# Tiles of the normed input made by ScalarE beside the histogram, and edge weights of the attention gather kept in PSUM

### What does this kernel compute?

```python
x = X (6250, 256); edge_index = [src, dst] (100000 edges, in order of dst)
xn = layernorm(x)
# L0 gnn (twice): agg = segment_sum(relu(h[src]), dst); relu((h + agg) @ w1 + b1) @ w2 + b2
x = x + gnn(xn) + linear_attention_with_layernormed_k_v(xn)
x = x + layernorm(x) @ fw.T + fb
xn = layernorm(x)
# L1 gnn (the attention gather, "gat"):
h = xn @ W;  el = h @ Wl.T;  er = h @ Wr.T            # (6250, 64), 4 heads
e = exp(leaky_relu(el[src] + er[dst], 0.2))
w = e / max(segment_sum(e, src), 1e-12)[src]
out = elu(stack([segment_sum(w[:, q] * h[dst], src) for q in range(4)]) + b)
x = x + out + rms_linear_attention_block(xn)
x = x + top2_of_8_experts(layernorm(x))               # gamma, beta, gelu, 256-512-256
return x
```

### What was edited?

The loads of X are issued by ScalarE's queue at its start and no longer by SyncE's queue behind the small loads. In `begin` the statistics come before the histogram; ScalarE makes xn and relu(xn) straight from X by scale and bias, then ACC in a loop of its own; the transposes stand between the histogram's products in TensorE's order; the old places of the statistics and transposes are removed (left out below). In `gat` the exponentials are written twice, to a PSUM bank that VectorE's products read and to M; the banks for sums go from four to three.

```diff
@@ -218,13 +218,6 @@
                 load(m.kbp[lo:lo + 64, :], m.kb.rearrange("(p a) -> p a", a=1))
                 load(m.vgr[:, lo:lo + 64], row_to_all(m.vg))
                 load(m.vbr[:, lo:lo + 64], row_to_all(m.vb))
-            whole = (TILES - 1) * P
-            for g in range(4):
-                sp.dma_start(m.X[:, g * 12 * D:(g + 1) * 12 * D].rearrange("p (i d) -> p i d", d=D),
-                             m.x[g * 12 * P:(g + 1) * 12 * P, :].rearrange("(i p) d -> p i d", p=P)).then_inc(x_in, 16)
-            sp.wait_ge(x_clear, 1)
-            sp.dma_start(m.X[0:TAIL, (TILES - 1) * D:TILES * D], m.x[whole:N, :]).then_inc(x_in, 16)
-            sp.wait_ge(x_in, 80)
             sp.wait_ge(pads, 1)
             sp.dma_start(m.edges[0][E:EDGE_ROOM].rearrange("(a b) -> a b", a=1), pad_dst[:, :]).then_inc(pads_out, 16)
             sp.dma_start(m.edges[1].rearrange("(p c) -> p c", p=P), none[:, :]).then_inc(pads_out, 16)
@@ -232,6 +225,7 @@
                          none[:, 0:RUNS * RUN // P]).then_inc(pads_out, 16)
             sp.wait_ge(pads_out, 48)
             sp.wait_ge(loaded, count[0])
+            sp.wait_ge(x_in, 80)
 
         @block.gpsimd
         def _(pool):
@@ -283,6 +277,12 @@
 
         @block.scalar
         def _(act):
+            whole = (TILES - 1) * P
+            for g in range(4):
+                act.dma_start(m.X[:, g * 12 * D:(g + 1) * 12 * D].rearrange("p (i d) -> p i d", d=D),
+                             m.x[g * 12 * P:(g + 1) * 12 * P, :].rearrange("(i p) d -> p i d", p=P)).then_inc(x_in, 16)
+            act.wait_ge(x_clear, 1)
+            act.dma_start(m.X[0:TAIL, (TILES - 1) * D:TILES * D], m.x[whole:N, :]).then_inc(x_in, 16)
             act.wait_ge(consts, 1)
             nc.scalar.copy(m.tri_bf[:, :], m.tri[:, :])
             nc.scalar.copy(m.ident_bf[:, :], m.ident[:, :])
@@ -815,7 +815,7 @@
 def stage_begin(nc, m):
 
     with Stage(nc, "begin") as st:
-        CHUNKS, RING3, KEEP = COLS // CH, 3, 4
+        CHUNKS, RING3, KEEP = COLS // CH, 3, 6
         key = st.sb("key", [LANES, COLS])
         base = st.sb("base", [P, CH, TILES])
         off_i, bin_f = st.sb("off_i", [P, SC], I32), st.sb("bin_f", [P, SC])
@@ -830,7 +830,8 @@
         rank_i = st.sb("rank_i", [LANES, COLS], I32)
         wrong, bin_f2 = st.sb("wrong", [LANES, 4]), st.sb("bin_f2", [P, SC])
         parts = st.sb("parts", [P, TILES, 6])
-        va, vb = st.sb("va", [P, TILES]), st.sb("vb", [P, TILES])
+        va, vb, shift = (st.sb(n, [P, TILES]) for n in ("va", "vb", "shift"))
+        scaled = st.sem("scaled")
         xn, rx, xt = (st.sb(n, [P, w, D]) for n, w in (("xn", KEEP), ("rx", 2), ("xt", 2)))
         hist, tr = st.ps("hist"), [st.ps(f"tr{k}") for k in range(4)]
@@ -856,6 +857,26 @@
             v.drain()
             nc.vector.tensor_copy(key[:, :], key_i)
             v.drain()
+            for i in range(TILES):
+                nc.vector.bn_stats(parts[:, i, :], m.X[:, i * D:(i + 1) * D])
+            v.drain()
+            f = lambda k: parts[:, :, k]
+            nc.vector.tensor_tensor(va[:, :], f(1), f(4), ALU.add)
+            nc.vector.tensor_tensor(vb[:, :], f(1), f(4), ALU.subtract)
+            nc.vector.tensor_tensor(m.rms_out[:, :], f(2), f(5), ALU.add)
+            v.drain()
+            nc.vector.tensor_scalar(m.mean[:, :], va[:, :], 0.5, None, ALU.mult)
+            nc.vector.scalar_tensor_tensor(out=vb[:, :], in0=vb[:, :], scalar=0.25, in1=vb[:, :], op0=ALU.mult, op1=ALU.mult)
+            v.drain()
+            nc.vector.scalar_tensor_tensor(out=vb[:, :], in0=m.rms_out[:, :], scalar=1.0 / D, in1=vb[:, :], op0=ALU.mult, op1=ALU.add)
+            v.drain()
+            nc.vector.tensor_scalar(va[:, :], vb[:, :], 1e-5, None, ALU.add)
+            v.drain().then_inc(var_done, 1)
+            v.wait_ge(root_done, 1)
+            nc.vector.reciprocal(m.rstd[:, :], m.rms_out[:, :])
+            v.drain()
+            nc.vector.scalar_tensor_tensor(out=shift[:, :], in0=m.mean[:, :], scalar=-1.0, in1=m.rstd[:, :], op0=ALU.mult,
+                                           op1=ALU.mult).then_inc(scaled, 1)
             for c in range(CHUNKS):
                 if c >= RING3:
                     v.wait_ge(hot_used, c - RING3 + 1)
...
@@ -928,19 +934,6 @@
             v.drain()
             nc.vector.tensor_copy(nbr[:, :, :], part[:, :, :])
             v.drain().then_inc(slots_ready, 1)
-
-            v.wait_ge(root_done, 1)
-            nc.vector.reciprocal(m.rstd[:, :], m.rms_out[:, :])
-            v.drain()
-            for i in range(TILES):
-                x, k = m.X[:, i * D:(i + 1) * D], i % KEEP
-                if i >= KEEP:
-                    v.wait_ge(xn_turned, i - KEEP + 1)
-                    v.wait_ge(rx_made, i - KEEP + 1)
-                nc.vector.tensor_scalar(xn[:, k, :], x, m.mean[:, i:i + 1], m.rstd[:, i:i + 1],
-                                        ALU.subtract, ALU.mult).then_inc(xn_made, 1)
-                nc.vector.tensor_scalar(m.ACC[:, i * AW:i * AW + D], x, m.mean[:, i:i + 1], m.rstd[:, i:i + 1],
-                                        ALU.subtract, ALU.mult)
 
             v.wait_ge(slots_turned, 1)
             for k, t in enumerate((m.LOC, m.GI)):
@@ -965,14 +958,26 @@
                 return nc.tensor.matmul(hist[:, 0:CT], m.ones_bf[0:LANES, :], m.zeros_bf[0:LANES, 0:CT], start=start,
                                         stop=not start, skip_group_check=True)
 
+            def turn(i):
+                pe.wait_ge(xn_made, i + 1)
+                if i >= 2:
+                    pe.wait_ge(xt_made, i - 1)
+                for c in range(2):
+                    last = nc.tensor.transpose(pt[i % 2][:, c * P:c * P + P], xn[:, i % KEEP, c * P:c * P + P], m.ident[:, :])
+                last.then_inc(xn_turned, 1)
+
             edge_of_sum(True)
             for c in range(CHUNKS):
                 pe.wait_ge(hot_made, c + 1)
                 nc.tensor.matmul(hist[:, 0:CT], m.ones_bf[0:LANES, :], flat(oh[c % RING3]), start=False, stop=False,
                                  skip_group_check=True).then_inc(hot_used, 1)
+                if c % 2 == 1:
+                    turn(c // 2)
             edge_of_sum(False).then_inc(hist_done, 1)
             pe.wait_ge(wrong_made, 1)
             nc.tensor.matmul(hist[:, CT:CT + 1], m.ones[0:LANES, :], wrong[:, 3:4], start=True, stop=True).then_inc(wrong_sum, 1)
+            for i in range(CHUNKS // 2, TILES):
+                turn(i)
             ordered.pe_order(pe)
             pe.wait_ge(known, 1)
             with pe.If(pe.value_load(m.unsorted[0:1, 0:1], min_val=0, max_val=1) != 0):
...
 
         @block.scalar
         def _(act):
             act.wait_ge(var_done, 1)
             nc.scalar.activation(m.rms_out[:, :], va[:, :], ACT.Sqrt).then_inc(root_done, 1)
+            act.wait_ge(scaled, 1)
+            for i in range(TILES + 2):
+                if i < TILES:
+                    x, k = m.X[:, i * D:(i + 1) * D], i % KEEP
+                    if i >= KEEP:
+                        act.wait_ge(xn_turned, i - KEEP + 1)
+                    nc.scalar.activation(xn[:, k, :], x, ACT.Identity, scale=m.rstd[:, i:i + 1],
+                                         bias=shift[:, i:i + 1]).then_inc(xn_made, 1)
+                    if i >= 2:
+                        act.wait_ge(out_rx[i % 2], i // 2 * 16)
+                    nc.scalar.activation(rx[:, i % 2, :], x, ACT.Relu, scale=m.rstd[:, i:i + 1],
+                                         bias=shift[:, i:i + 1]).then_inc(rx_made, 1)
+                if i >= 2:
+                    j = i - 2
+                    act.wait_ge(xn_turned, j + 1)
+                    if j >= 2:
+                        act.wait_ge(out_xt[j % 2], j // 2 * 16)
+                    nc.scalar.copy(xt[:, j % 2, :], pt[j % 2][:, 0:D]).then_inc(xt_made, 1)
             for i in range(TILES):
-                act.wait_ge(xn_made, i + 1)
-                if i >= 2:
-                    act.wait_ge(out_rx[i % 2], i // 2 * 16)
-                nc.scalar.activation(rx[:, i % 2, :], xn[:, i % KEEP, :], ACT.Relu).then_inc(rx_made, 1)
-                act.wait_ge(xn_turned, i + 1)
-                if i >= 2:
-                    act.wait_ge(out_xt[i % 2], i // 2 * 16)
-                nc.scalar.copy(xt[:, i % 2, :], pt[i % 2][:, 0:D]).then_inc(xt_made, 1)
+                nc.scalar.activation(m.ACC[:, i * AW:i * AW + D], m.X[:, i * D:(i + 1) * D], ACT.Identity, scale=m.rstd[:, i:i + 1],
+                                     bias=shift[:, i:i + 1])
 
         @block.sync
         def _(sp):
             sp.dma_start(m.edges[0][0:E].rearrange("(p c) -> p c", p=LANES), m.packed[:, :]).then_inc(as_is, 16)
             sp.wait_ge(as_is, 16)
+            for i in range(TILES + 2):
+                if i < TILES:
+                    sp.wait_ge(rx_made, i + 1)
+                    sp.dma_start(m.relu_xn_table[i * P:(i + 1) * P, :], rx[:, i % 2, :]).then_inc(out_rx[i % 2], 16)
```

(27 more changed lines are left out.)

### Where does the old version spend its time?

The page is one execution under the profiler, slowest core; times in us unless marked ns, Lnnn a source line. Parts: engine busy times, 40 slices in busy tenths (PEclk is TensorE's granted clock), DMA queues, the critical chain, the costliest instruction groups (busy, mean ns, idle before and its releaser), DMA issues. The chain is left out here.

```text
span 4519.3 us, 62899 instructions
## 1 busy us (share of the span) xinstructions
PE 3230.3 (71%) x14543; PEld 2390.6 (53%) x14544; DVE 3020.6 (67%) x7441; ACT 2114.3 (47%) x4996; POOL 2731.8 (60%) x2846
## 2 busy tenths in 40 slices
PE   4367777777766667777776947777777774599993
PEld 1155555555544545555555935565655553466662
DVE  5677777777766777777776437777777777644444
ACT  0334444434433334444443437777777775632220
POOL 0177776667647776777774657777777771034441
PEclk6588888888887888888888968888898886599996
DMA  2434433333323333333332211111111122311115
GB/s 90 132 110 115 118 114 108 109 109 113 109 83 108 110 102 98 110 110 110 109 110 70 70 44 35 34 35 34 35 34 34 35 30 23 143 44 60 60 61 191
DMA packets 233964, 378.40 MB, mean 84 GB/s; under 512 B 72570, under 2 KB 157027, under 8 KB 233404
## 3 DMA queue, kind: packets, MB, share of 16 engines
q0 software_dynamic: 120320, 278.00, 23.9%
q1 hardware_dynamic: 106896, 90.66, 6.3%
q10 hardware_dynamic: 6444, 6.40, 0.4%
HBM read 318.43 MB, written 56.42 MB: 83 GB/s over the span
## 5 line engine op out<-in xcount | busy, mean ns | idle before, releaser
L1482 PE MATMUL conv_ps<-conv_msg,conv_S 128*128 128x256 f32 x3328 | 1071.4, 471 | 406.5 <-DVE ACC L1492 313.3
L1482 PEld LDWEIGHTS conv_ps<-conv_msg,conv_S 128*128 128x128 f32 x3328 | 736.7, 235 | 652.8 <-DVE ACC L1492 317.0
L1458 POOL DMA_INDIRECT conv_msg<-relu_xn_table,GI x832 | 790.1, 950 | 384.2 <-issue 248.6
L1458 POOL DMA_INDIRECT conv_msg<-conv_table,GI x832 | 796.3, 957 | 327.5 <-issue 249.3
L2326 POOL DMA_INDIRECT gat_msg<-attn_table,GI x832 | 827.0, 994 | 266.6 <-issue 253.4
L1492 DVE TENSOR_TENSOR ACC<-ACC,conv_ps 128x256 f32 x1664 | 701.9, 422 | 414.7 <-issue 246.2
L1467 ACT ACTIVATE conv_S<-iota_row,LOC 128x128 f32<-128x128 f32 x1664 | 507.4, 388 | 541.2 <-PE conv_ps L1482 531.9
L2383 PE MATMUL gat_ps<-gat_M,gat_S 128*128 128x260 f32 x1664 | 508.4, 459 | 101.7 <-DVE gat_M L2484 96.7
L2383 PEld LDWEIGHTS gat_ps<-gat_M,gat_S 128*128 128x128 f32 x1664 | 366.3, 229 | 182.9 <-DVE gat_M L2484 112.2
L2441 DVE TENSOR_TENSOR ACC<-ACC,gat_ps 128x260 f32 x832 | 350.0, 421 | 33.4 <-PE gat_ps L2383 9.6
L1513 ACT COPY conv_hs<-ACC 128x256 f32 x98 | 39.6, 404 | 593.6 <-DVE ACC L1492 593.6
(11 more groups left out here) (549 smaller groups left out, 5770.1 us busy)
## 6 DMA issues: line engine op xcount, KB each, us to landing
conv_msg<-relu_xn_table,GI POOLq DMA_INDIRECT x832, 2.8
conv_msg<-conv_table,GI POOLq DMA_INDIRECT x832, 2.8
gat_msg<-attn_table,GI POOLq DMA_INDIRECT x832, 2.5
combine_y<-answers SPq DMA_DIRECT2D x24, 512.0 KB
relu_xn_table<-begin_rx SPq DMA_DIRECT2D x49, 128.0 KB, 1.7
xnT<-begin_xt SPq DMA_DIRECT2D x49, 128.0 KB, 1.8
conv_kv_xt<-xnT SPq DMA_DIRECT2D x49, 128.0 KB
conv_table<-conv_a SPq DMA_DIRECT2D x49, 128.0 KB
```

Source lines behind the costliest of these rows:

```text
L1458: pool.indirect_dma_start(self.msg[:, h * RING + k, :], None, table, bass.IndirectOffsetOnAxis(ap=self.m.GI[:, t:t + 1], axis=0)).then_inc ...
L1482: self.nc.tensor.matmul(self.ps[k % self.NB][:, 0:D], self.S[:, r % 2, k, :], self.msg[:, r % self.DEEP * RING + k, :], start=True, stop=T ...
```

### How long did it take before?

| what | value |
|---|---|
| time, median of 3 runs | 4508.43 us (4506.62 to 4516.53) |
| profiled execution | 4520.99 us |
| its span in the profile | 4519.3 us |
| PE (TensorE matmul) busy | 3230.3 us, 71% |
| DVE (VectorE) busy | 3020.6 us, 67% |
| ACT (ScalarE) busy | 2114.3 us, 47% |
| POOL (GpSimd) busy | 2731.8 us, 60% |
| stage `load` | 0 to 47.1 us |
| stage `begin` | 47.1 to about 208 us |
| gathers of `gat` | 2665.6 to 3746 us |

### Did it help?

The kernel now needs 1.6% less time.

The changed kernel took 4439.83 us (median of 4 runs, 4438.14 to 4441.51), the kernel before beside it 4511.25 us (4506.62 to 4516.53). The ratio is 0.9837 with a 95% interval of 0.9824 to 0.9849: faster by 1.6%, or 71.4 us. The forecast was 4438 us.

A forecast was written before the change was run, and what follows sets the result against it. The prediction took the opening's serial chain and GpSimd's attention gathers to set the time: 4508 - 11 (loads) - 35 (opening stage) - 24 (attention) = 4438 us, range 4408 to 4470 us.

The forecast's parts named there:

- a gain of 11 us: Opening loads: X issued from the start by ScalarE's queue lets the stage end near 36 us, not 47; -11 us.
- 35 us forecast: Opening stage: tiles made by ScalarE beside histogram and tables take the 61 us tile loop off the chain; net about -35 us.
- 11 where 10 was said: Opening stage: statistics no longer hidden behind the gather of slots add back about 10 us.
- 5 where 6 was said: Histogram: transposes between its products in TensorE's order add roughly 6 us, 40 tiles at about 1.3 us against 46.4 us.
- The term mis-sized: Opening stage: slot turning, copies and stage end, formerly hidden in the tile loop, add back 10 us.
- ScalarE's share: Opening stage: ScalarE makes the tiles beside histogram and tables; its ACC pass, 49 times 0.45 us, ends before the slot tables.
- 24 us forecast: Attention gather: weights in PSUM return most of 39 us on 832 GpSimd gathers; after deductions, -24 us.
- the deduction for the chain of work on ScalarE: Attention gather: second exponential, wait for products and three banks make two rounds cost about 20.3 us, against 20.8 before.
- the strongest way to a slower kernel: Attention gather: single weights bank locks ScalarE to VectorE's products; two rounds take 23 us, total about 4577 us; slower 0.04.
- The step that failed: Opening loads: small loads still done at 24.8 us, then 8 us of transposes and copies, with X issued from the start.

### Why the time was right though one of three steps was wrong

The forecast was 4438 us and 4439.83 us (4438.14 to 4441.51) were measured, against 4511.25 us before. That the number came within 2 us is luck. Two errors cancelled: a gain of 11 us that didn't come, and two gains that were put 10 to 16 us too low together.

**Main cause.** Two parts made the time. With the opening stage of before put back the kernel took 4479.73 us, 39.9 us more, and the kernel before with the new opening stage alone took 4470.37 us, 40.7 us less: the gain is that of tiles made beside histogram and tables. With only VectorE's products in the attention stage reading their weights from SBUF again it took 4474.53 us, 34.7 us more: with the weights in PSUM the gathers beside the products no longer stretch.

**The opening stage: mechanism right, 35 us forecast, 40 measured.** The forecast took the tile loop from the chain and added statistics, a slower histogram and the work at the end that the loop had hidden. In the traces the statistics add 18.7 us (51.4 to 70.1) and the gather and slot work, rid of them, gives 7.6 back (22.7 to 15.1 us), so 11 where 10 was said; the histogram, held to the tiles' pace of 1.25 us for 40 of them (1.3 was said), takes 51.2 us instead of 46.3, 5 where 6 was said. The term mis-sized is the end of the stage, from where the slots' numbers are made to the barrier: it was 63.5 us with loop, copies and barrier and is 6.5 now, 57 us less, where the forecast took 61 off and put 10 back. ScalarE's share stayed in the shadow: with scale and bias an activation of 128x256 takes 607 to 618 ns, but they start 0.5 us apart, and its ACC pass ends 9 us before the stage.

**The attention stage: right in its cause, too low in size, 24 us forecast, 29 to 35 measured.** The forecast was that GpSimd sets the pace and that its gathers are stretched when VectorE's products have both inputs in SBUF; 832 gathers went from 994 to 949 ns, and with the operand alone put back to 993. The stage is 35 us shorter in the trace, 1044.4 us where it took 1079.4. By the medians it is worth 34.7 us with the operand put back and 29.0 us with the whole stage put back (4468.85 us). What was mis-sized is the deduction for the chain of work on ScalarE, which was said to hold two rounds of gathers at 20.3 us and so to leave 24 of the 39 us that the gathers could give back. First to last gather take 1044.4 us, which for 831 steps is 20.1 us for 16 of them, GpSimd's own pace of 949 ns and 0.3 us between. Who waited for whom in the changed kernel (us in total, times, longest):

```profile
ACT gat_weights L2384 <- DVE gat_M L2500: 148.8, 57, 4.5
...
DVE ACC L2457 <- PE gat_ps L2399: 101.1, 53, 6.6
...
POOL gat_msg L2339 <- DVE gat_M L2500: 4.3, 7, 0.9
```

The new wait is real: ScalarE stands 148.8 us for the products, and VectorE waits 101.1 us for sums. But the gathers run up to four rounds ahead, and GpSimd waited for products only 4.3 us. So the strongest way to a slower kernel, two rounds at 23 us, didn't come.

The Trainium skill, SBUF — State Buffer, Who interferes with whom, says that a VectorE instruction with two SBUF inputs contends with a GpSimd instruction that reads SBUF. The traces agree, for a gather that takes its indices from a table in SBUF (GI): one that starts 0.16 us into such a product took 1.35 us, and 0.94 us with the second input in PSUM.

**The loads: wrong, 11 us forecast, nothing measured.** The step that failed kept the small loads at 24.8 us while X moved beside them. The work that needs them started at 39.29 us: from 2 to 24.8 us the DMA share was 0.57 before and is 1.09 now, ScalarE's queue took 30 us to issue what SyncE's had issued in 15, and single issues of small loads took up to 3.67 us (2.06 before). The 8 to 9 us of transposes and copies stand behind the small loads, so the stage ended at 48.75 us instead of 47.1. With X on SyncE's queue again and the rest changed the kernel took 4436.15 us (4435.38 to 4441.3), the work behind the small loads started at 24.86 us and the stage ended at 47.9. Two orders of the same 9.8 MB end within 2 us of each other: one ends on X, the other on the small loads and what hangs on them.

The Trainium skill, DMA: Bandwidth & Descriptors, Issuing engines are not separate DMA queues, says that DMAs of the scalar, sync and gpsimd engines run on the same 16 DMA engines and interleave, and that a second issuing engine saves only issue time. The trace agrees that they interleave: beside X the small loads were in 14.5 us later. The issue of X did start 19 us earlier (0.82 us instead of 20.07), and none of that reached the end of the stage.

### What carries over to other kernels?

Where a stage's pace is the issue of gathers on GpSimd, look at the spread of their durations and not at the median alone (947 before and 944 after, but 1475 and 1180 ns at most), and at what VectorE reads while the long ones start. Work that is moved to an idle engine leaves the chain with its full length when it still ends before the chain does, as here with 9 us to spare; what it costs the others comes off the gain (of 61 us of tile loop 40 remained). A load moved to a second queue can gain nothing even where the DMA engines were busy only 57% of the time, as here; look at what hangs on the loads that it now shares them with.

### What did the runs show of the hardware?

- Which gathers are stretched, sorted by their start in the two timelines from 2700 to 3600 us. With the products' second input in SBUF again, 128 gathers began while a product ran and took 1.20 us in the mean: 1.31 to 1.41 us when they began 0.1 to 0.2 us into it, 1.22 to 1.29 at 0.2 to 0.3, and 0.94 to 0.95 at 0.6 us and later. In the first two groups the gather ended 1.49 to 1.51 us after the product's start, wherever it had begun, which is 0.8 us after the product's end: this fits a gather that is held until the product ends. The 156 that were under way when a product began took 0.942 us. With the weights in PSUM the 196 that began inside a product took 0.942 us. The products hardly suffer (685 ns against 678).
- TensorE's granted clock was 0.50 over 47 to 99.6 us before, where it did bf16 products of 128x490 for 47.91 of 52.50 us, and 0.93 over the same histogram after, where float32 transposes stand between them, busy 36.15 of 51.20 us. 0.50 is the level of 1.2 GHz; 0.93 is mostly that of 2.4 GHz. With the opening stage of before and the changed loads it was 0.50 over the histogram too, though it had been 0.99 over the loads. The clock isn't what made the histogram longer: without transposes VectorE's instructions start 0.58 us apart and TensorE waits for them, and with transposes two of them go with each tile of 1.25 us, for ScalarE is busy 49.04 of 51.20 us.
- Two executions of the same kernel differed by 10 us in 2450 in the stretch of the convolutions (2454.4 and 2444.8 us), in code that no change touches, more than the 5 us between the two ways of putting the attention stage back.
